# Layer 2's attention: another order of score units, maxima units and the maxima's transposes in TensorE's turn

### What is the reference?

```python
x = L0_attn_hidden_states                 # (4, 512, 512)
...
def _L2_attn_ref(x, w_qkv, w_o):          # 32 query heads, 8 key heads, head dim 16
    ...
    keys = jnp.repeat(xk, N_REP, axis=1)
    values = jnp.repeat(xv, N_REP, axis=1)
    scale = 1.0 / jnp.sqrt(jnp.float32(HEAD_DIM))
    scores = jnp.einsum('bhsd,bhtd->bhst', xq, keys) * scale
    causal = jnp.tril(jnp.ones((seq, seq), dtype=bool))
    scores = jnp.where(causal, scores, -jnp.inf)
    probs = jax.nn.softmax(scores, axis=-1)
    out = jnp.einsum('bhst,bhtd->bhsd', probs, values)
```

### What does the change do?

In turns of layer 2's attention TensorE takes its items in another order. The value matmuls keep their place between maxima units 5 and 6, and everything from there on is as before.

- before: score 0; maxima 0; transposes; maxima 1; score 1; maxima 2; score 2; maxima 3, 4; score 3; maxima 5; values; ...
- after: score 0; maxima 0, 1; score 1; maxima 2; transposes; maxima 3; score 2, 3; maxima 4, 5; values; ...

ScalarE copies the transposed maxima after its exponentials of score unit 2, where it copied them after those of unit 1. The second line of ScalarE's that the diff touches has the same value in both cases. Layer 3's attention keeps its order.

```diff
--- before.py
+++ after.py
@@ -2014,9 +2014,9 @@
                     act.wait_ge(score_psum, n * UNITS + u + 1)
                     act.activation(PT[i % 2][:, heads[0]:heads[-1] + 1, OFF[j]:OFF[j] + N], scores_of(u),
                                    ACT.Exp, scale=SCALE).then_inc(exp_ready, 1)
-                    if u == 1 and more(n, 1):
+                    if u == (2 if select else 1) and more(n, 1):
                         maxima((i + 1) % NBUF, n + 1)
-                    if u == 3 and from_group(n, 1):
+                    if u == (3 if select else 3) and from_group(n, 1):
                         out_rows(n)
 
             maxima(0, 0)
@@ -2185,6 +2185,14 @@
                 i2 = (i + 2) % NBUF
                 ahead, behind = more(n, 2), from_group(n, 1)
 
+                def values_of(tiles):
+                    for j in tiles:
+                        if j == 0:
+                            pe.wait_ge(v_loaded[(i - 1) % 2], 16 * (2 * r + (i - 1) // 2 + 1))
+                        ins = values(i - 1, n, j)
+                    if j == NT - 1:
+                        ins.then_inc(pv_done, 1)
+
                 def beside(units):
                     if ahead:
                         tops(i2, n + 2, units)
@@ -2195,6 +2203,26 @@
                     pe.wait_ge(loaded[i2], 16 * NL * (r + (i + 2) // NBUF + 1))
                     if isinstance(n, int) and n < 2:
                         pe.wait_ge(ones_set[i2], 2)
+                if select:
+                    beside((0, 1))
+                    score_unit(i, n, 1)
+                    beside((2,))
+                    if more(n, 1):
+                        turn_maxima(n + 1)
+                    beside((3,))
+                    score_unit(i, n, 2)
+                    score_unit(i, n, 3)
+                    beside((4, 5))
+                    if behind:
+                        values_of(range(NT))
+                    beside((6, 7))
+                    score_unit(i, n, 4)
+                    beside((8, 9))
+                    if behind:
+                        turn_out(n)
+                    beside((10,))
+                    score_unit(i, n, 5)
+                    return
                 beside((0,))
                 if more(n, 1):
                     turn_maxima(n + 1)
```

### What did one profiled run look like?

One profiled execution on the slowest core, in us unless ns is written; L12 is line 12 of the kernel. 1 busy time (PEld: TensorE's weight loads), 2 busy tenths in 40 slices (PEclk: granted clock), 3 DMA queues, 4 the chain that ended last, 5 costly groups with the idle time before them and its releaser, 6 DMA issues. The chain is left out here.

```text
span 2239.0 us, 30284 instructions
## 1 busy us (share of the span) xinstructions
PE 2062.7 (92%) x9701; PEld 1200.8 (54%) x9702; DVE 1165.9 (52%) x3020; ACT 719.3 (32%) x1202; POOL 415.8 (19%) x610
## 2 busy tenths in 40 slices
PE   7999999899879599999889799995999799999899
PEld 3444444455545366666544344443666577777644
DVE  1446355788646477777401255423333676676323
ACT  1111111345412156556500022210323355555410
POOL 1000000123325122222311122202443000000050
PEclk8999999999989699999999899997999799999999
DMA  7030110121138657777553246469544377777482
GB/s 288 0 117 0 57 57 0 57 89 57 57 115 185 148 97 127 120 128 124 143 196 130 81 131 206 124 216 285 157 142 140 73 125 126 131 128 126 134 277 89
DMA packets 144868, 278.89 MB, mean 125 GB/s; under 512 B 56973, under 2 KB 67350, under 8 KB 131895
## 3 DMA queue, kind: packets, MB, share of 16 engines
q1 hardware_dynamic: 132966, 243.65, 42.7%
q0 software_dynamic: 6560, 21.50, 3.7%
q10 hardware_dynamic: 5248, 12.59, 1.6%
HBM read 188.22 MB, written 85.26 MB: 122 GB/s over the span
## 5 line engine op out<-in xcount | busy, mean ns | idle before, releaser
L2015 ACT ACTIVATE g_PT<-g_pS 128x1024 f32<-128x1024 f32 (+1 forms) x192 | 166.0, 881 | 130.7 <-PE g_pS L2147 128.6
L2015 ACT ACTIVATE d_PT<-d_pS 128x1024 f32<-128x1024 f32 (+1 forms) x192 | 163.6, 881 | 126.2 <-PE d_pS L2144 125.9
L2066 DVE CUSTOM_DVE_ANT_0 g_MS<-g_pX,g_MASK 128x512 f32<-128x512 f32 (+1 forms) x256 | 152.4, 623 | 92.1 <-PE g_pX L2128 86.9
L2066 DVE CUSTOM_DVE_ANT_0 d_MS<-d_pX,d_MASK 128x512 f32<-128x512 f32 (+1 forms) x256 | 152.7, 623 | 74.3 <-PE d_pX L2128 69.8
L1810 PE MATMUL f_pA<-f_W,f_XT 128*128 128x512 f32 x384 | 175.8, 600 | 12.0 <-DMA f_RBIAS<-in_rbias 12.0
L2128 PE MATMUL d_pX<-d_KS,d_QS 96*128 96x256 f32 (+3 forms) x512 | 160.3, 378 | 24.6 <-DVEq L2058 16.4
L2128 PE MATMUL g_pX<-g_KS,g_QS 96*128 96x256 f32 (+3 forms) x512 | 162.1, 382 | 12.4 <-DVEq L2058 10.1
L2144 PE MATMUL g_pS<-g_QS,g_KS 104*128 104x256 f32 (+3 forms) x512 | 134.4, 341 | 2.8 <-DMA g_QS<-g_MR 2.4
L2038 POOL TENSOR_SCALAR_AFFINE_SELECT d_PT<-d_PT 128x512 f32<-128x512 f32 x128 | 81.5, 637 | 282.3 <-ACT d_PT L2015 282.2
L2128 PEld LDWEIGHTS d_pX<-d_KS,d_QS 96*128 96x128 f32 x512 | 85.3, 197 | 69.4 <-DVE d_MX L2066 29.7
L496 PE MATMUL a_pO<-a_MW,a_SG 128*128 128x512 f32 x256 | 119.8, 604 | 0.0
(11 more groups left out here) (391 smaller groups left out, 3567.8 us busy)
## 6 DMA issues: line engine op xcount, KB each, us to landing
d_QS<-c_q SPq DMA_DIRECT2D x64, 256.0 KB, 4.5
d_KS<-c_k SPq DMA_DIRECT2D x128, 128.0 KB, 5.7
g_QS<-f_q SPq DMA_DIRECT2D x64, 256.0 KB, 4.3
g_KS<-f_k SPq DMA_DIRECT2D x128, 128.0 KB, 5.6
m_W<-in_w SPq DMA_DIRECT2D x12, 1024.0 KB, 18.8
j_ys<-j_Y SPq DMA_DIRECT2D x48, 256.0 KB, 3.3
f_v<-f_V SPq DMA_DIRECT2D x4, 1088.0 KB, 4.6
g_V<-f_v SPq DMA_DIRECT2D x32, 136.0 KB, 2.9
```

What stands on the lines that cost most here:

```text
L2015: act.activation(PT[i % 2][:, heads[0]:heads[-1] + 1, OFF[j]:OFF[j] + N], scores_of(u), ACT.Exp, scale=SCALE).then_inc(exp_ready, 1)
L2066: dve.tensor_tensor_reduce(MS[:, u, 0:N], maxima_of(i * TOPS, u)[:, 0], MASK[:, S - N:S], 1.0, -BIG, ALU.add, ALU.max, MX[:, t, h:h + 1]). ...
```

### How fast was the old version?

| what | value |
|---|---|
| time, median of 3 | 2238.01 us (2237.86 to 2240.62) |
| the profiled execution | 2240.66 us, span 2239.0 us |
| PE busy over the span | 2062.7 us (92%) |
| VectorE (DVE) busy over the span | 1165.9 us (52%) |
| ScalarE (ACT) busy over the span | 719.3 us (32%) |
| layer 2's attention | about 787 to 1120 us of the span |

### What happened to the run time?

Change in run time: -0.26%.

| what | before | after |
|---|---|---|
| median, runs side by side | 2234.95 us (2231.54 to 2240.77, 14 runs) | 2229.95 us (2225.56 to 2236.53, 14 runs) |
| ratio to before | 1 | 0.9974, 95% interval 0.9962 to 0.9987 |
| span of the profiled execution | 2239.0 us | 2226.7 us |
| from the first to the last of VectorE's 32 splits in layer 2's attention | 321.23 us | 315.03 us |

The change is faster by 0.26% (0.13 to 0.38%), which is 5.8 us of 2234.95. (The ratio is not the quotient of the two medians; these differ by 5.0 us.) The two profiled spans differ by 12.3 us, more than that: the first split is at 775.27 us of the span before and at 767.36 after, so 7.9 us of it lie ahead of the code that changed. Profiled runs of five other kernels with the same code up to there have their first split between 761.97 and 771.35 us; that part is scatter.

What follows compares the result with a forecast made beforehand. The prediction took the chain between TensorE's maxima units and VectorE through two PSUM banks to pace a turn's first half: 0.40 us won, some paid back, 0.30 a turn, 30 turns, 9 us; predicted 2229 us, range 2223 to 2237.

Steps and rivals of the forecast that it cites:

- VectorE's wait for the second unit pays: Layer 2's attention, first half of a turn: VectorE stands 0.22 us for unit 1; with no instruction removed, gain comes from waits.
- The fourth maximum forward by 0.40 us: VectorE's first four maxima in a turn: all 0.61 us apart after the change, so 0.92 + 0.70 - 2 x 0.61 = 0.40 us.
- 0.10 us paid back: TensorE's turn: unit 2 waits idle for the first maximum and unit 4 leaves later, costing 0.10 us a turn.
- 0.30 us forecast: Whole turn: value matmuls and all behind them come forward 0.30 us, over 30 turns 9 us.
- The time of 2229 us: Whole kernel's predicted time after the change: 2229 us, range 2223 to 2237, faster 0.72, within 0.2% 0.20.
- The other side: TensorE's own work binds; unit 2's wait of about 0.3 us costs 30 x 0.1 = 3 us, 2241 us; slower 0.08.
- several us to spare before the next turn: ScalarE's later copy of the transposed maxima: it has several us of slack before the next turn.

### Why was the prediction right, and where its sizes were off?

**The main cause.** VectorE reduces the first four maxima units of a turn one after the other, the fifth and sixth share two PSUM banks with them, and TensorE's value matmuls stand behind the sixth unit, which waits for the fourth maximum. From the value matmuls to the second instruction of VectorE's next split, at the end of its turn, it takes 6.79 us in either kernel. Before, the second unit stood behind four transposes that waited for VectorE's split, so the second maximum started 0.88 us after the first. The change brings this to 0.62 us, the value matmuls come 3.09 instead of 3.31 us after the first maximum, and the turn takes 10.12 instead of 10.33 us. This is shown: exchanging just the second unit and the transposes in the kernel before, with nothing else moved, gave the same, ratio 0.9974 (0.9960 to 0.9989) beside the full change's 0.9974 (0.9962 to 0.9987), turn 10.10 us.

**The forecast that VectorE's wait for the second unit pays: right.** It was a gain by a removed wait in the chain, with no work removed, and the profile agrees: 1855 matmuls in 250 us instead of 1809 at an unchanged granted clock of 1.00. Shortening VectorE's first four reads (half of their columns left out) made the stage 9.6 us shorter still, with TensorE's work whole (whole time 2219.76 us, ratio 0.9943). So VectorE's part of this chain holds the turn, though TensorE is busy 244.88 of 250 us and VectorE 186.16.

**The fourth maximum forward by 0.40 us: over-sized; this is the step that missed.** The sum put all four maxima at VectorE's own pace of 0.61 us, and took the first distance from one turn's 0.92, whose median is 0.88. Measured over the turns, the distances went from 0.88 + 0.70 + 0.62 = 2.20 us to 0.62 + 0.67 + 0.67 = 1.96, which is 0.24 us. The last two stay above 0.61 for different reasons. (Units are numbered from 0, so unit 2 is the third.)

From the second to the third the floor is the way around one bank: VectorE ends its read, TensorE fills the bank again, VectorE reads it. The first maximum was over at 911.03, the third unit's matmul started at 911.16, the third maximum at 911.70, 0.67 us in all. With half of the columns left out, where a read takes 0.42 us, this distance stayed 0.67 us, which shows that it isn't VectorE's time. The Trainium skill, Perfetto Trace Analysis, section Optimizing Tensor Performance, says that independent matmul groups should rotate through PSUM banks so that the evacuation of one overlaps the next one's matmuls. The trace agrees, and shows what two banks leave over: the 0.61 us in which VectorE reads the other bank hide all but 0.06 of the 0.67 us way around.

From the third to the fourth it is the transposes' new place: they run at 911.50, and the fourth unit starts behind them at 911.86. With half of the columns left out VectorE was done with that bank at 955.39, yet the unit started at 955.88 behind transposes of 955.52, and the distance was 0.67 us again. With just the second unit and the transposes exchanged, no transposes stand ahead of the fourth unit, and the distance was 0.62 us; there they stand ahead of the third unit, and the third maximum came 0.71 us after the second in one turn.

**0.10 us paid back, because unit 2 waits and unit 4 comes late: the waits are there, but not as a further cost.** TensorE stands 0.20 us at unit 2. This wait is a link of the way around the bank, so its price is the 0.06 us above. The fifth maximum waits 0.18 us for unit 4, but from the fourth maximum to the value matmuls it took 1.13 us, before 1.12. With unit 4 put between the two score units VectorE's wait for it went and the turn stayed at 10.12 us, so this wait lies beside the chain. The two misses partly cancel: 0.40 - 0.10 = 0.30 us forecast, 0.21 measured, over 30 turns 6.3 us instead of 9; the stage shows 6.2 and the whole time 5.8.

**The time of 2229 us** lies near the measured 2229.95 partly by luck: the kernel before had a median of 2238.01 us in the three runs that the forecast started from and 2234.95 in all 14, those three among them. The gain itself was forecast at 9 us and measured at 5.8.

**The other side, TensorE's own work binds and the wait at unit 2 costs 3 us: didn't come.** The kernel became faster. The weight loads' waits were mostly traded: 14.4 us at the transposes went, and 12.0 us came at the maxima units. TensorE's own idle time still fell, from 8.87 to 5.12 us of 250, as it must when the same work fits into a shorter turn; the sum of the waits doesn't tell which of them paid. If saving the idle time at the transposes were the gain, moving them alone behind the third unit would have given it; that kernel was slower than the one before, ratio 1.0017 (1.0003 to 1.0031), with a turn of 10.47 us, because the fourth unit then stood behind the transposes and a score unit, and the fourth maximum came 1.03 us after the third.

**The other parts of the change.** The score units two and three in a row won nothing alone, with the transposes left in their old place (turn 10.34 us; ratio 1.0016, 1.0000 to 1.0033). They are what makes the transposes' new place harmless, by leaving only the transposes ahead of the fourth unit. ScalarE's later copy is neutral as forecast: with it put back the turn is 10.14 us and the ratio 0.9978 (0.9966 to 0.9990). The reason given for it, several us to spare before the next turn, isn't borne out. In one turn of the changed kernel the DMA of the turned maxima was issued at 934.33 us and the score unit that needs them ran at 939.80, 5.47 us later, without a recorded wait. With half of VectorE's columns left out, and so a shorter turn, that unit had to wait for the DMA in four turns; the longest wait was 0.84 us, and the unit started 6.24 us after the issue. The later copy brings the issue from 7.24 us ahead of the next split's second instruction to 6.26 (medians); how much slack is left in the changed kernel no run measured.

### What carries over to other kernels?

When two engines hand work to each other through two PSUM banks, look at the distances between the consumer's starts, not at either engine's busy share: a distance above both the consumer's own time and the way around one bank points at an item in the producer's order that stands in the wrong place, and one exchange may be the whole gain. Size such a gain with the way around one bank (release, matmul, read) as the floor beside the consumer's own time, and count a new wait as a cost only if what is released by it lies on the chain. Take distances as medians over many turns: one turn said 0.92 us where the median was 0.88.

### What was not expected of the hardware?

The way around one bank, from the end of VectorE's read of it to the start of its next read of the same bank, with one 512-column matmul between them, is 0.67 us and did not move when VectorE's instruction went from 0.69 to 0.42 us. With the same code up to there, the first split of layer 2's attention fell between 761.97 and 775.27 us of the span in seven profiled executions. That scatter is larger than the change's effect, so the spans of two profiles don't resolve it; times taken from within the stage do, and so does the ratio over 14 runs each.
